# The experts' second layer as three products of high and low parts, two blocks behind the first, and the routing tables built over a longer time

## The diff under test

Routing: the zero rows of partly filled blocks are replaced by copies of real rows (their shares are unused), sent by three indirect DMAs in the midst of the rows instead of fifteen ahead of them, and the steps of VectorE that build the tables are spread over turns 0 to 5 of the shared expert; first-layer weights of the experts 8 to 14 are loaded in turns 5 to 7. Experts: the bias of the second layer is added on VectorE from a copy spread over all partitions. ScalarE and VectorE split each block's activations, and in the first turn all second-layer weights, into FP32R high and low parts. The second layer stands two blocks behind the first; from block 8 on it is high x high, high x low and low x high.

```diff
-                        sp.dma_start(xg_dram[NF * P:NB * P, :].rearrange("(b p) d -> p b d", p=P),
-                                     bcast(zero[:, :], 1, NB - NF)).then_inc(s_tail, 16)
+                        for lo in range(0, RW, P):
+                            hi = min(lo + P, RW)
+                            sp.dma_start(xg_dram[NF * P:NB * P, lo:hi].rearrange("(b p) d -> p b d", p=P),
+                                         bcast(ident[:, 0:hi - lo], 1, NB - NF)).then_inc(s_tail, 16)
...
-                    sp.wait_ge(s_routed, 2)
-                    sp.wait_ge(s_pos, len(parts))
-                    sp.wait_ge(s_comb, len(halves))
                     for c in range(1, NC):
                         sp.wait_ge(s_xlo, min(c + 2, NC))
                         load_w1(c - 1)
-                        if c + 7 < E:
-                            load_w1(c + 7)
+                        if c == 5:
+                            sp.wait_ge(s_routed, 1)
+                            sp.wait_ge(s_pos, len(parts))
+                            sp.wait_ge(s_comb, len(halves))
+                        for e in range(3 * c - 7, min(3 * c - 4, E)):
+                            if c >= 5:
+                                load_w1(e)
...
-                        pool.wait_ge(s_ppos, 1)
-                        for e in range(E):
-                            send(ppos[:, e:e + 1], zero[:, :])
...
+                        if first and n == 1:
+                            pool.wait_ge(s_ppos, 1)
+                            for g in range(2):
+                                pool.indirect_dma_start(
+                                    out=xg_dram[:, :].rearrange("(g r) d -> g (r d)", r=GR),
+                                    out_offset=bass.IndirectOffsetOnAxis(ap=ppos[:, g:g + 1], axis=0),
+                                    in_=xg[:, 0:GR, :].rearrange("p i d -> p (i d)"), in_offset=None).then_inc(s_scat, 16)
+                            send(ppos[:, 2:3], xg[:, 0, :])
...
                     def positions():
                         count()
+                        place(0)
+
+                    def later():
                         if first:
                             pads()
-                        place(0)
-                        soften(1)
-                    turn(0, (positions, lambda: place(1), fold_low, lambda: place(2)))
-                    turn(1, (lambda: shares(1), blocks, words, fill))
-                    for c in range(2, NC):
+                        place(1)
+
+                    def rest():
+                        shares(1)
+                        place(2)
+
+                    def nothing():
+                        pass
+                    long_step = (None, later, rest, blocks, fill, words, nothing, nothing)
+                    turn(0, (positions, nothing, fold_low, lambda: soften(1)))
+                    for c in range(1, NC):
                         n = E * KF // 10
-                        turn(c, [lambda q=q: fold(q * n, (q + 1) * n) for q in range(2 * (c - 3), 2 * (c - 2))] if c >= 3 else ())
+                        q = 2 * (c - 3)
+                        if c >= 3:
+                            turn(c, (lambda: fold(q * n, (q + 1) * n), long_step[c],
+                                     lambda: fold((q + 1) * n, (q + 2) * n)))
+                        else:
+                            turn(c, (nothing, long_step[c]))
...
                 aT = [sb(f"{tag}_eaT{p}", [P, KF, P], scope=sc) for p in range(2)]
+                aTs = [sb(f"{tag}_eaTs{p}", [P, 2, KF, P], FP32R, scope=sc) for p in range(2)]
+                w2s = [sb(f"{tag}_ew2s{n}", [P, E * KF * D], FP32R, scope=sc) for n in range(2)]
...
                         sp.dma_start(xg[b % R][:, :], xg_dram[b * P:(b + 1) * P, :]).then_inc(s_in[b % R], 16)
+                        if b == 0:
+                            sp.dma_start(b2[:, :], bcast(fc2_b.rearrange("e d -> (e d)"), 0, P)).then_inc(s_b2, 16)
...
                         b = U * h + q
                         act.wait_ge(s_h, b + 1)
+                        after(act, s_alo, b - 1)
+                        if isinstance(h, int) and h == 0:
+                            after(act, s_y, b - 1)
                         for f in range(KF):
-                            last = act.activation(ge[q % 2][:, f, :], ph[q % 2][:, KF + f, :], ACT.Gelu,
+                            last = act.activation(aT[q % 2][:, f, :], ph[q % 2][:, KF + f, :], ACT.Gelu,
                                                   bias=w1s[q % R][:, b1 + KF + f:b1 + KF + f + 1])
                         last.then_inc(s_ge, 1)
+
+                    def a_high(h, q):
+                        b = U * h + q
+                        act.wait_ge(s_a, b + 1)
+                        after(act, s_y, b - 1)
+                        act.activation(aTs[q % 2][:, 0, :, :], aT[q % 2][:, :, :], ACT.Copy).then_inc(s_ahi, 1)
+
+                    def w2_high(e):
+                        act.activation(w2_of(w2s[0], e), w2_of(w2, e), ACT.Copy).then_inc(s_whi, 1)
...
+                            if not first or q >= 1:
+                                a_high(*at(h, q, -1))
                             gelu(h, q)
+                            if first:
+                                for e in range(2 * q, min(2 * q + 2, E)):
+                                    w2_high(e)
+                        if last:
+                            a_high(h, U - 1)
...
                         dve.wait_ge(s_ge, b + 1)
-                        after(dve, s_y, b - 1)
                         for f in range(KF):
                             last = dve.scalar_tensor_tensor(aT[q % 2][:, f, :], ph[q % 2][:, f, :],
-                                                            w1s[q % R][:, b1 + f:b1 + f + 1], ge[q % 2][:, f, :],
+                                                            w1s[q % R][:, b1 + f:b1 + f + 1], aT[q % 2][:, f, :],
                                                             ALU.add, ALU.mult)
                         last.then_inc(s_a, 1)
 
-                    def scale(h, q):
+                    def a_low(h, q):
                         b = U * h + q
+                        dve.wait_ge(s_ahi, b + 1)
+                        dve.tensor_tensor(aTs[q % 2][:, 1, :, :], aT[q % 2][:, :, :], aTs[q % 2][:, 0, :, :].bitcast(FP32),
+                                          ALU.subtract).then_inc(s_alo, 1)
+
+                    def w2_low(e):
+                        dve.wait_ge(s_whi, e + 1)
+                        dve.tensor_tensor(w2_of(w2s[1], e), w2_of(w2, e), w2_of(w2s[0], e).bitcast(FP32),
+                                          ALU.subtract).then_inc(s_wlo, 1)
+
+                    def scale(h, q, e):
+                        b = U * h + q
+                        if isinstance(h, int) and b == 0:
+                            dve.wait_ge(s_b2, 16)
                         dve.wait_ge(s_y, b + 1)
                         dve.wait_ge(s_share, b + 1)
-                        dve.tensor_scalar(y[q % R][:, :], py[q % 2][:, :], share[q % R][:, 0:1], None,
+                        dve.tensor_tensor(y[q % R][:, :], py[q % 2][:, :], b2[:, bass.ds(e * D, D)],
+                                          ALU.add).then_inc(s_yb, 1)
+                        dve.wait_ge(s_yb, b + 1)
+                        dve.tensor_scalar(y[q % R][:, :], y[q % R][:, :], share[q % R][:, 0:1], None,
                                           ALU.mult).then_inc(s_ysb, 1)
 
                     def turn(h, first, last):
+                        words = [word_of(dve, h, 0)]
                         for q in range(U):
                             meta(h, q)
+                            if not first or q >= 1:
+                                a_low(*at(h, q, -1))
                             product(h, q)
-                            if not first or q >= 1:
-                                scale(*at(h, q, -1))
+                            if q in (1, 6):
+                                words.append(word_of(dve, h, len(words)))
+                            if not first or q >= 2:
+                                scale(*at(h, q, -2), expert(dve, words, q - 2))
+                            if first and q >= 1:
+                                for e in range(2 * q - 2, min(2 * q, E)):
+                                    w2_low(e)
+                        if last:
+                            a_low(h, U - 1)
+                            for q in range(U - 2, U):
+                                scale(h, q, expert(dve, words, q))
...
-                    def fc2(h, q, e):
+                    def fc2_whole(h, q, e):
                         b = U * h + q
                         pe.wait_ge(s_a, b + 1)
-                        after(pe, s_ysb, b - 1)
-                        pe.matmul(py[q % 2][:, :], ones3[:, :], bias[:, bass.ds(e * D + B2, D)], start=True, stop=False)
+                        after(pe, s_yb, b - 1)
```

(118 more changed lines are left out.)

1 line of the change is left out of this document (removed).

## The program it belongs to

```python
def ffn(x):                       # called twice, before and after the attention
    comb = scatter(top_3(softmax(xt @ gate_w.T)), normalised)        # 4096 tokens, 15 experts
    h = einsum('td,efd->etf', xt, fc1_w) + fc1_b[:, None, :]         # D = 256, F = 256
    xh, g = h[..., :F], h[..., F:]
    a = gelu(g) * xh * geglu_mult[:, None, :]
    yexp = einsum('etf,edf->etd', a, fc2_w) + fc2_b[:, None, :]
    y = einsum('etd,te->td', yexp, comb)
    hs = xt @ s_fc1_w.T + s_fc1_b                                    # shared expert, FS = 512
    return y + (gelu(hs[..., FS:]) * hs[..., :FS] * s_geglu_mult) @ s_fc2_w.T + s_fc2_b

x = x + 0.5 * ffn(layernorm(x)); x = x + attention(layernorm(x)); x = x + 0.5 * ffn(layernorm(x))
```

## Where the time went without the edit

| what | value |
|---|---|
| time, median of 3 | 1585.59 us (1584.14 to 1585.66) |
| the profiled execution, and its span | 1585.11 us, 1583.2 us |
| TensorE busy over the span, mean granted clock | 1395.1 us (88%), 0.944 |
| 400 to 500 us (experts of m1) | TensorE 100.00 us busy, VectorE 37.99, ScalarE 65.08, GpSimd 52.25, granted clock 1.00 |
| 1300 to 1400 us (experts of m2) | TensorE 100.00 us busy, VectorE 37.49, ScalarE 65.01, GpSimd 52.43, granted clock 1.00 |
| ScalarE's copy of 128x256 (L877), VectorE's scaling of 128x256 (L926) | 0.380 us, 0.475 us |
| first input load of the experts' stage of m1; last second-layer product of m2 | 208.1 us; starts at 1553.7 us |
| fullest of 40 slices for the DMA engines | 303 GB/s |

### Profiler output for the unedited kernel

How to read it: one execution, slowest core, us unless ns; L and a number is a source line. 1 busy time by engine, 2 the same in 40 slices (tenths; PEclk the granted TensorE clock), 3 DMA queues, 4 the chain that set the end, 5 groups by cost and what they waited for, 6 DMA issues and landing times. The chain is left out here.

```text
span 1583.2 us, 29250 instructions
## 1 busy us (share of the span) xinstructions
PE 1395.1 (88%) x8822; PEld 1106.3 (70%) x8823; DVE 853.4 (54%) x2082; ACT 831.4 (53%) x1770; POOL 911.8 (58%) x753
## 2 busy tenths in 40 slices
PE   5889979999999658899999997377997999999992
PEld 3668879999999623454445544256886999999992
DVE  6855423333333236898999989378452333333331
ACT  6424346666666435555555554273342666666661
POOL 3477745555555435697788877217772455555552
PEclk9999989999999868999999999589998999999996
DMA  9455745555555531001211000416555455555556
GB/s 303 142 196 183 241 106 93 90 91 91 92 89 92 94 102 29 25 17 64 67 63 58 14 28 27 135 53 219 198 184 166 84 90 90 92 88 91 86 85 116
DMA packets 140475, 165.15 MB, mean 104 GB/s; under 512 B 20227, under 2 KB 124995, under 8 KB 139811
## 3 DMA queue, kind: packets, MB, share of 16 engines
q0 software_dynamic: 42192, 61.14, 22.3%
q1 hardware_dynamic: 89750, 94.57, 19.7%
q10 hardware_dynamic: 8448, 8.39, 1.5%
HBM read 88.38 MB, written 84.80 MB: 109 GB/s over the span
## 5 line engine op out<-in xcount | busy, mean ns | idle before, releaser
L955 PE MATMUL m_eph<-m_exT,m_ew1s 128*128 128x128 f32 x3520 | 432.6, 276 | 0.0
L955 PEld LDWEIGHTS m_eph<-m_exT,m_ew1s 128*128 128x128 f32 x3520 | 414.1, 193 | 0.5 <-issue 0.3
L917 DVE SCALAR_TENSOR_TENSOR m_eaT<-m_eph,m_ew1s,m_ege 128x128 f32<-128x128 f32 x440 | 134.0, 346 | 411.1 <-ACT m_ege L883 411.1
L849 POOL DMA_INDIRECT sum_scratch<-m_ey,m_esidx x110 | 170.9, 1554 | 167.4 <-DVE m_esidx L908 157.9
L883 ACT ACTIVATE m_ege<-m_eph,m_ew1s 128x128 f32<-128x128 f32 x440 | 137.9, 364 | 218.7 <-PE m_eph L955 218.7
L362 POOL DMA_INDIRECT xg_scratch<-m_xg,m_pos x192 | 200.4, 1044 | 77.2 <-issue 58.2
L868 ACT ACTIVATE m_ew1s<-m_w 128x1028 f32 x220 | 233.1, 1060 | 21.3 <-PEq L171 10.0
L966 PE MATMUL m_epy<-m_w,m_eaT 128*128 x880 | 226.6, 380 | 0.0
L736 PE MATMUL m_ph<-m_xTs,m_ws1s 128*128 128x512 f32 x768 | 182.1, 394 | 11.8 <-DVE m_aT L539 11.8
L1207 POOL TENSOR_TENSOR t_P<-t_S,t_rT 128x512 f32<-128x512 f32 x128 | 161.7, 1281 | 45.6 <-DVE t_S L1307 41.2
L736 PEld LDWEIGHTS m_ph<-m_xTs,m_ws1s 128*128 128x128 f32 x768 | 143.3, 189 | 44.1 <-DVE m_xTs L527 9.2
(11 more groups left out here) (197 smaller groups left out, 1953.0 us busy)
## 6 DMA issues: line engine op xcount, KB each, us to landing
m_exg<-xg_scratch SPq DMA_DIRECT2D x220, 136.0 KB, 2.3
m_w<-in_fc_wT SPq DMA_DIRECT2D x30, 512.0 KB
t_part<-sum_scratch SPq DMA_DIRECT2D x16, 512.0 KB, 5.5
m_w<-in_fc_wT SPq DMA_DIRECT2D x30, 256.0 KB, 6.4
m_xg<-in_x SPq DMA_DIRECT2D x8, 512.0 KB, 7.3
sum_scratch<-m_xr ACTq DMA_DIRECT2D x8, 512.0 KB, 5.0
x_scratch<-t_x SPq DMA_DIRECT2D x8, 512.0 KB, 2.9
t_xr<-x_scratch SPq DMA_DIRECT2D x8, 512.0 KB, 3.9
```

What stands on the lines that cost most here:

```text
L849: pool.indirect_dma_start(out=sums[b % 2][:, :], out_offset=bass.IndirectOffsetOnAxis(ap=sidx[b % R][:, 0:1], axis=0), in_=y[b % R][:, :], ...
L917: last = dve.scalar_tensor_tensor(aT[q % 2][:, f, :], ph[q % 2][:, f, :], w1s[q % R][:, b1 + f:b1 + f + 1], ge[q % 2][:, f, :], ALU.add, A ...
L955: last = pe.matmul(ph[q % 2][:, f, :], w1s[q % R][:, k * 2 * F + f * P:k * 2 * F + (f + 1) * P], xT[q % 2][:, k, :], start=k == 0, stop=k ...
```

## Expected

The prediction took TensorE to set the pace in the experts' stage, with the other engines waiting. Its terms, 49 + 2 - 6 - 14 + 8 = 39 us gained, gave 1547 us, range 1528 to 1568.

## Timing with the edit

New time over old: 0.9834, so faster.

The changed kernel takes 1559.18 us (median of 4 runs, 1557.08 to 1560.24) against 1585.62 us; the ratio is 0.9834, 95% interval 0.9819 to 0.9848. It is faster by 26.4 us (1.7%), inside the stated range and 12 us slower than the stated 1547. The profiled execution has a span of 1558.5 us, against 1583.2.

What follows compares the result with a forecast made beforehand.

Steps and rivals of the forecast that it cites:

- 2.74 predicted: Experts' stage: a block takes 2.01 + 0.73 = 2.74 us on TensorE, 0.24 less than the 2.98 before.
- the steady blocks: Experts' stage, the 102 blocks from block 8 on, in two phases: 0.24 us less each, 49 us gained.
- the first blocks: Experts' stage, first 8 blocks: they lose only their bias product, 2 us gained in all.
- the splitting: Experts' stage, first turn: splitting fifteen weight matrices slows its blocks, 3 us a phase given back.
- the longer ScalarE and VectorE chains: Experts' stage: these or the adds set the pace, 3.15 us a block, about 1615 us; chance of slower 0.08.
- 0.73 for its six products: Experts' second layer: six products at about 0.12 us each, as in the shared expert, replace four slow ones.
- a net 4: Experts' first turns: 2 us gained by the lost bias product against 3 us a phase given back for splitting.
- The bias load: Experts' stage start: the 1.97 MB spread bias delays block 1 by 6.5 us at 303 GB/s, 14 us in both phases.
- The step that failed: routing: Routing: spreading the tables returns most of TensorE's 7.2 us wait for VectorE's activation product, 8 us over both phases.
- The scatters: Routing: GpSimd spends 16.6 us on fifteen zero scatters; their ending close behind limits the routing gain to 8 us.

## Looking back

### Why the prediction was right, and where a step failed

**The main cause of the gain.** Faster was right, and for the reason given: TensorE sets the pace of the experts' stages, and the second layer became shorter there. A block went from 2.98 to 2.72 us (2.74 predicted). From the first layer of block 0 to that of block 109 this gave 22.6 us in m1 and 23.5 in m2, 46.1 together; the prediction had 49 + 2 - 6 = 45 for the steady blocks, the first blocks and the splitting. With float32 products put back in all blocks and all else left, a block took 2.87 us and the kernel 1592.94, slower than the kernel before at 1583.03 on that chip, where the changed kernel stands at 1556.8. So the three products are worth 0.15 us a block and the bias product that left TensorE 0.11; standing two blocks behind is worth nothing by itself. In the steady blocks the longer ScalarE and VectorE chains, which the prediction named as its danger, did not set the pace (82 and 68 us busy of 100).

That these sums agree so well is in part luck. The block was added up from 2.01 us for what precedes the second layer and 0.73 for its six products; measured are 1.92 and 0.80, and why the first part became shorter was not tried. At the measured 0.26 us a block, 204 steady blocks alone give 53 us. The first turns took back 7 of them, where the prediction had a net 4: there the blocks did not lose their bias product's time but took 3.17 us, and ScalarE, which splits the weights besides, was busy without a pause; that it set the pace there is read from the trace and was not tried. This is the stretch of five such blocks in m1 (the columns are TensorE, its weight loads, VectorE, ScalarE, GpSimd, then the granted clock, the DMA share and GB/s):

```profile
231.75:247.60 15.85, 15.54 (x111) 13.74 (x110) 14.28 (x39) 15.85 (x42) 7.60 (x4) 1.00 0.43 74
```

The Trainium skill, page FP8 and Floating Point Precision, section TensorE Precision Notes, counts four passes for a true float32 product. The two float32 products of a block (four instructions in the trace, 0.86 us) are eight passes by that count, and six products of high and low parts are six if each is one of those passes: an estimate of 0.21 us saved. The runs show 0.15, and the measurement decides.

**The bias load, right, a little too dear.** The spread bias queued between blocks 0 and 1 was priced at 14 us. It cost 5.39 us in m1 and 4.89 in m2, 10.3 together, by the start of block 0's first layer against the stage's first load. With the bias loaded behind block 4's rows instead, 10.4 us came back at this place, and the kernel took 1543.82 us, 13 us less than the changed kernel.

**The step that failed: routing.** The prediction said that spreading the table steps would return most of TensorE's wait for VectorE, 8 us over both phases. Instead routing, from the shared expert's first product to the first load of the experts' stage, took 5.35 us longer in m1 and 0.5 us less in m2. The waits were moved, not removed: from turns 0 and 1 to one wait of 1 to 3.5 us in each of turns 1 to 5, with what stayed in turn 0 13.0 us in m1 where 11.1 had been (the prediction had counted 7.2 of these), and 9.4 in m2 where 8.5 had been. The mechanism is the order on VectorE: each step stood behind the subtraction that makes the low part of an activation. That one waits for ScalarE's copy of the high part, and the copy until TensorE's second layer of the turn before has freed the split activations. So VectorE idled 5.39 us with the step behind it, and then did step and products one after the other while TensorE waited. With each step put ahead of that subtraction, and nothing else changed, the kernel took 1530.61 us, 26 us less than the changed kernel; routing became 19.2 us shorter in m1 and 10.6 in m2. The Trainium skill, page TensorE: Matmul & The Clock Gate, section Architectural detail, says that VectorE's queue is strictly first in, first out. The trace agrees: the step that stood behind those 5.39 us of idle time ran in that time once it stood ahead.

Part of the loss is TensorE's clock. Busy times of three stretches of the changed kernel about the largest of these waits (columns as above):

```profile
78.00:81.00 3.00, 0.00 (x0) 0.00 (x0) 2.93 (x5) 0.57 (x1) 2.39 (x3) 1.00 0.43 157
81.00:85.00 4.00, 3.70 (x12) 2.98 (x13) 2.10 (x4) 0.63 (x1) 3.08 (x4) 0.72 0.74 234
85.00:89.00 4.00, 4.00 (x19) 3.12 (x18) 1.37 (x2) 1.54 (x3) 3.08 (x4) 0.85 0.63 237
```

TensorE did nothing for 3 us, and then ran partly at the lower level, 1.2 instead of 2.4 GHz (means of 0.72 and 0.85): 24 products took 7.3 us instead of 5.6. Three such falls in m1 account for 5 us, and with the steps ahead the granted clock was 1.00 through 80 to 160 us. The kernel before had one fall in the same stretch, behind a wait of 3.36 us, and its second-layer products took 1.8 us more in all. This is also why the old order of steps, put back in the changed kernel, returned only 2.4 us in m1: it had the same 11.1 us of waits as the kernel before, but the clock fell behind three of them (36 products in 10.93 us instead of 8.46, 24 in 7.41 instead of 5.63).

The scatters, which the prediction expected to end close behind, no longer held the stage, and that gave a little. In m1 of the kernel before, the first load of the experts' stage came 4.80 us after the last store of the shared expert, behind the last scatter, which GpSimd started at 205.03 us. In the changed kernel the last scatter starts at 188.51 us and the load comes 3.40 us after the store, as in m2 of both kernels (3.41 and 3.40). So 1.4 us of what TensorE lost in m1 did not reach the stage's start; this is read from the two traces.

**A term that was missing: the ends.** From the first layer of block 109 to the next stage's first load, m1 took 10.52 us before and 13.82 after; to the end of the span, m2 took 33.86 and 37.09. These 6.5 us were in no term. Three second layers instead of two are left after the last first layer, each with a longer chain on VectorE, and the last add waits for an earlier one. GpSimd's last adds in the timeline of m1, first before:

```profile
540.96 1.55 POOL L849 DMA_INDIRECT sum_scratch<-m_ey,m_esidx  x1 [1.21 <-DVE m_ey L926]
542.82 1.55 POOL L849 DMA_INDIRECT sum_scratch<-m_ey,m_esidx  x1 [0.30 <-issue]
```

and after:

```profile
531.60 1.55 POOL L895 DMA_INDIRECT sum_scratch<-m_ey,m_esidx  x1 [0.59 <-issue]
534.52 1.55 POOL L895 DMA_INDIRECT sum_scratch<-m_ey,m_esidx  x1 [1.36 <-DMA sum_scratch<-m_ey,m_esidx]
```

The last add starts 6.2 us after the last first layer began before the change, and 9.8 after it. This is read from the two traces; a shorter end was not tried.

The sum, measured: -46.1 in the blocks, +10.3 for the bias load, +4.8 in routing, +6.5 at the ends, -0.3 elsewhere: -24.8 for spans that differ by 24.7. The prediction had -45, +14, -8 and nothing at the ends. So routing was off by 13 us and the ends by 6.5, and the blocks and the bias load made up for 5 of these.

### What to carry to other kernels

Where an engine works in order, spreading work over later turns gains only if each piece stands ahead of the wait whose time it is to fill; a piece behind that wait is added to the chain, here worth 26 us of 1557. A large constant that is loaded at the head of a stage should be queued behind the rows that the stage starts with (10 to 13 us here). When a pipeline is made a block longer, its end has to be priced as well as its pace.

### What was not expected of the hardware

In the steady blocks after the change TensorE's weight loads are busy 100.00 us of 100, as the products are; before the change the loads had 94.57. The six FP32R products of a block take 0.80 us from their start to the next transposes, 0.13 each, and the loads of twelve in the shared expert took 1.51 us, 0.13 each, too. So the loads move in step with these products, and whether loads or products then set the pace was not tried. Whether the granted clock fell behind a wait did not go by the wait's length. In the changed kernel the products after waits of 2.35 and 2.00 us took 7.3 us, and those after one of 2.41 us 5.72. With the bias loaded later, which leaves the routing stage as it was, it came out the other way: 5.72 us after the same wait of 2.35 us, and 7.29 after one of 2.40.
